# A state-space stage with two more decay buffers in SBUF, taps spread over slots, and a new schedule beside the recurrence

## Chip, cores and metric

One core of a Trainium2 chip runs the whole network in one launch. The metric is device time in microseconds, the median of three runs. Engines are named as in the profile: PE (TensorE matmul), PEld (its weight loads), DVE (VectorE), ACT (ScalarE), POOL (GpSimd), SP (the queue that issues DMAs here).

## What is computed

A network of nine stages over 32 × 113 tokens of width 256. The change touches the fourth, a bidirectional Mamba block; each direction is, after a layer norm:

```python
xz = x @ in_w.T
xh, z = jnp.split(xz, 2, axis=-1)
xc = silu(conv_b + sum(xp[:, k:k + L, :] * conv_w[:, k] for k in range(D_CONV)))   # 4 taps, xp is xh padded
proj = xc @ xproj_w.T                                                             # dt, Bm, Cm
delta = jax.nn.softplus(dt @ dt_w.T + dt_b)
deltaA = jnp.exp(jnp.einsum('bld,dn->bldn', delta, A))
deltaBu = jnp.einsum('bld,bln->bldn', delta * xc, Bm)
def step(h, inp):
    dA, dBu, c = inp
    h = dA * h + dBu
    y = jnp.einsum('bdn,bn->bd', h, c)
    return (h, y)
# scan over the sequence, then
y = (ys + xc * D_param) * silu(z)
return y @ out_w.T
```

There are 512 inner channels (4 blocks `j` of 128 partitions) and 16 states `n`.

## The kernel before

`mamba` works on groups of four batch rows (452 columns), eight groups, each with a forward and a backward pass: 16 passes, which the code calls halves. They are handed to `run` in two calls of eight, with a first call for the front of pass 0 alone and an empty pass at the end that only brings the last output out. Every engine walks the same schedule by itself; semaphores tie them.

A half has 64 slots. Slot i is state n = i // 4 and block j = ORDER[i % 4], so the blocks come as 0, 2, 1, 3. In a slot ACT writes the decay `exp(step * A)` of one block into the PSUM bank `dA(i % 2)` (L1373, `decays`), and DVE scans it with `dBu` (L1507, `recur`). Blocks 0 and 1 land in SBUF (`ssm_hs`), blocks 2 and 3 in the one PSUM bank `HS_BANK`, which DVE itself multiplies with C one slot later (L1517, `output_term`, on even slots), before the next scan may write that bank. POOL makes `dBu` for two blocks at a time, one state ahead (L1447, `input_terms`), and the C product of blocks 0 and 1 (L1456, `output_terms`), which waits for the scan of slot 4n + 2. PE adds the products up with an identity matrix (L1284, `product`), for state n − 1 in slots of state n, in the order 2, 3, 0, 1.

Since the decays alternate between two banks, `decays(i)` waits for scan i − 2. The sequences are kept apart by a zero in the first column of each row's decay, written once per half (`starts_zero`, L1579).

Beside the recurrence, in fixed slots, each half finishes the pass before (gates L1544, output product `OUT_MM` L1306, residual `RES` L1548) and prepares the next one (`front`): input product `X_MM` (L1323), conv start on ACT (`TAP`, L1391) and three taps on DVE (L1526), product for z (`Z_MM` L1330, copied by ACT at `Z_RAW`, L1398), Silu (two calls of two blocks, L1403 and L1408, each with a table load before and, L1410, after), `XP_MM` (L1337), its copies to `bc_rows` and `dt_in` (`ROWS`, L1415 and L1416) and a DMA that sends the rows out, then four times `DT_MM` (L1346), Abs, Exp, Ln on ACT (L1423, L1427, L1429) and the step on DVE (L1558), and on POOL `du` (L1463). In each half of direction 1 a layer norm for the next group comes on top (`MEAN` to `SCALE`). All these products share one PSUM bank, `XZ`: each waits until the one before has been read. An engine does `beside(hf, i)` after its own work of slot i, in program order.

Of the kernel before, what the change touches and what calls it, by code (L numbers as in the profile page):

```python
# [1117 lines left out]
def mamba(nc, h, c, params):  # L1118
# [18 lines left out]
    MEAN, CENTRE, SQUARE, VAR, RSTD, SCALE = -1, 1, 2, 4, 6, 7  # L1137
    GATE = (2, 3, 4, 5)
    OUT_MM, RES = (8, 11), (11, 14)
    X_MM = [14 + 7 * m for m in range(IB)]  # L1140
    TAP = [17 + 7 * m for m in range(IB)]
    Z_MM = [18 + 7 * m for m in range(IB)]
    Z_RAW = [21 + 7 * m for m in range(IB)]
    SILU = (31, 40)
    XP_MM, ROWS = 43, 46
    DT_MM = [47 + 4 * m for m in range(IB)]
    ABS, LOG = ([47 + k + 4 * m for m in range(IB)] for k in (2, 3))
    STEP = [50 + 4 * m for m in range(IB)]

    scratch = nc.dram_tensor("ssm_rows", [2, 2, S, GT], F32).ap()  # L1150

    with Stage(nc, "ssm_late") as sl, Stage(nc, "ssm") as st:
# [17 lines left out]
        mag = norm.square  # L1170
        bc = st.sbuf("bc", [P, RING, 2, GT])
# [16 lines left out]
        def dA(k):  # L1188
            return A_BANK[k][:, 0:GT]
# [6 lines left out]
        with nc.Block() as block:  # L1196
# [32 lines left out]
            def _(dve):  # L1229
                for k in range(2):  # L1230
                    nc.vector.memset(starts(k, 0), 0.0)
# [12 lines left out]
        def run(parts, weights_late=False):  # L1244
# [8 lines left out]
            with nc.Block(no_gpsimd_drain=True) as block:  # L1253
# [18 lines left out]
                def _(pe):  # L1272
# [14 lines left out]
                    def beside(hf, i):  # L1287
# [7 lines left out]
                        if hf.out_cols is not None and i in OUT_MM:  # L1295
# [3 lines left out]
                            else:  # L1299
                                pe.wait_ge(s["yz_done"], IB * (hf.outs + 1))  # L1300
                                if hf.norm_in is not None:
                                    pe.wait_ge(norm.ready, hf.norms + 1)
# [60 lines left out]
                def _(act):  # L1363
                    def decays(hf, i):
                        n, j = i // IB, ORDER[i % IB]
                        if i >= 2:
                            act.wait_ge(s["scan_done"], SLOTS * hf.r + i - 1)
                        elif hf.r:
                            act.wait_ge(s["starts_zero"], 2 * (hf.r - 1) + i + 1)
# [3 lines left out]
                        nc.scalar.activation(rows(dA(i % 2))[:, :, lo:lo + N - 1],  # L1373
# [3 lines left out]
                    def beside(hf, i):  # L1377
# [5 lines left out]
                        if hf.norm_in is not None and i == RSTD:  # L1383
                            act.wait_ge(norm.var_ready, hf.norms + 1)
                            nc.scalar.activation(norm.log_var[:, :], XZ[:, 0:GT], ACT.Ln, bias=c["eps"][:, 0:1]).then_inc(norm.log_ready, 1)
                            act.wait_ge(norm.log_ready, hf.norms + 1)
                            nc.scalar.activation(XZ[:, 0:GT], norm.log_var[:, :], ACT.Exp, scale=-0.5).then_inc(norm.rstd_ready, 1)
# [32 lines left out]
                        if hf.front and i in ABS:  # L1420
                            m = ABS.index(i)
                            act.wait_ge(s["dt_mm"], IB * hf.fronts + m + 1)
                            nc.scalar.activation(mag[:, m % 2, :], XZ[:, 0:GT], ACT.Abs).then_inc(s["mag_done"], 1)  # L1423
                        if hf.front and i in LOG:
                            m = LOG.index(i)
                            act.wait_ge(s["mag_done"], IB * hf.fronts + m + 1)
# [1475 lines left out]
```

## Time and profile before

| | |
|---|---|
| median of three runs | 6328.03 us |
| the runs | 6285.76, 6328.03, 6336.6 us |
| the profiled execution | 6285.76 us, its span 6284.0 us |
| busy share of the span | PE 80%, PEld 53%, DVE 58%, ACT 34%, POOL 35% |
| granted TensorE clock, mean | 0.878 |
| recurrence in `mamba` | 1511.5 to 3252 us |
| POOL `dBu` (L1447) | 512 instructions, 1065.4 us busy |
| POOL output terms (L1456) | 256 instructions, 538.3 us busy |
| DVE scans (L1507) | 1024 instructions, 1116.5 us busy |
| ACT decays (L1373) | 1024 instructions, 647.6 us busy |

The shares are averages over nine stages with different limits; for this change only the stretch of `mamba` counts. A line of the timeline gives the start, the length, engine, line and operation of an instruction (or of a run of like ones, xN), and in brackets how long its engine had stood before it and what released it. Instructions of DVE and POOL overlap the next by some hundredths of a microsecond, so the distance from start to start is less than the length.

### The profile page before, as it was taken

How to read it: one execution, taken by the hardware profiler on the slowest of the kernel's cores; microseconds unless marked ns; L12 is line 12 of the kernel's file. 1: busy time of each engine (PE TensorE's matmuls, PEld its weight loads, DVE VectorE, ACT ScalarE, POOL GpSimd, SP SyncE). 2: the span in 40 equal slices, each digit the busy share in tenths (PEclk: the TensorE clock that was granted, in tenths of full speed). 3: DMA queues.
4: the chain of work that ended last, by engine and by line, in shares of the span. 5: the costliest groups of instructions: out<-in, count | busy, mean ns of one | idle time of the engine just before them, and what ended most of it. 6: DMA issues, size and time to landing. Idle time of an engine off the chain costs nothing. (4 is left out here: it accounts for less than half of the span.)

```text
span 6284.0 us, 65221 instructions
## 1 busy us (share of the span) xinstructions
PE 5038.4 (80%) x21148; PEld 3320.6 (53%) x21148; DVE 3675.6 (58%) x7247; ACT 2136.0 (34%) x3642; POOL 2209.6 (35%) x1326
## 2 busy tenths in 40 slices
PE   7887568965888887888868875866765999999999
PEld 4565336732333333333324443853333898989899
DVE  3665211234898988989873222025554677767775
ACT  1332211103556555555632222234442222222222
POOL 1222030043999999999960000000000221122111
PEclk8767689976999999989979987988887999999999
DMA  1001123311222222222210001630001000000000
GB/s 63 0 0 43 38 69 104 98 56 58 69 72 69 69 69 65 69 69 69 69 58 0 5 0 67 251 144 0 0 0 70 2 4 4 4 3 4 4 4 4
DMA packets 154586, 290.22 MB, mean 46 GB/s; under 512 B 24422, under 2 KB 136083, under 8 KB 145521
## 3 DMA queue, kind: packets, MB, share of 16 engines
q1 hardware_dynamic: 147296, 268.70, 12.8%
q0 software_dynamic: 6144, 14.04, 0.7%
q10 hardware_dynamic: 912, 4.63, 0.2%
q8 instruction: 115, 1.88, 0.1%
q14 instruction: 119, 0.97, 0.1%
HBM read 256.65 MB, written 33.42 MB: 46 GB/s over the span
## 5 line engine op out<-in xcount | busy, mean ns | idle before, releaser
L1284 PE MATMUL ssm_ps<-ssm_hc,net_ident 128*128 128x452 f32 x2048 | 958.4, 595 | 190.6 <-DVE ssm_hc L1517 106.6
L1447 POOL TENSOR_TENSOR ssm_dBu<-ssm_du,ssm_bc 128x904 f32<-128x904 f32 x512 | 1065.4, 2103 | 14.0 <-DMA ssm_bc<-ssm_rows 11.7
L1373 ACT ACTIVATE ssm_ps<-ssm_step,ssm_decay 128x448 f32<-128x448 f32 x1024 | 647.6, 636 | 665.6 <-DVE ssm_ps L1507 433.9
L1284 PEld LDWEIGHTS ssm_ps<-ssm_hc,net_ident 128*128 128x128 f32 x2048 | 391.3, 203 | 726.8 <-issue 346.4
L2713 POOL TENSOR_TENSOR peer_hot_cols<-peer_hot_cols,peer_codesT 128x512 f32<-128x512 f32 (+1 forms) x240 | 285.7, 1191 | 1161.8 <-DVE peer_hot_cols L2729 1161.8
L1507 DVE TENSOR_TENSOR_SCAN ssm_ps<-ssm_ps,ssm_dBu 128x452 f32<-128x452 f32 x512 | 565.1, 1104 | 128.3 <-ACT ssm_ps L1373 44.1
L1507 DVE TENSOR_TENSOR_SCAN ssm_hs<-ssm_ps,ssm_dBu 128x452 f32<-128x452 f32 x512 | 551.4, 1077 | 62.7 <-ACT ssm_ps L1373 37.3
L1456 POOL TENSOR_TENSOR ssm_hc<-ssm_hs,ssm_bc 128x904 f32<-128x904 f32 x256 | 538.3, 2103 | 75.2 <-DVE ssm_hs L1507 74.9
L2623 PE MATMUL peer_ps<-peer_xn,peer_down 128*128 128x226 f32 x2048 | 453.0, 368 | 22.8 <-issue 15.6
L2638 PEld LDWEIGHTS peer_ps<-peer_hot_cols,peer_hot_rows 128*128 128x128 f32 x3616 | 437.8, 193 | 23.8 <-DVE peer_hot_rows L2726 22.4
L2726 DVE TENSOR_TENSOR peer_hot_rows<-peer_ramp,peer_codesT 128x1024 f32<-128x1024 f32 (+1 forms) x240 | 282.7, 1178 | 283.7 <-PE peer_ps L2638 253.6
L2638 PE MATMUL peer_ps<-peer_hot_cols,peer_hot_rows 128*128 128x64 f32 x3616 | 429.1, 273 | 18.5 <-DVE peer_hot_rows L2726 18.5
L2665 PE MATMUL peer_ps<-peer_hid,peer_up 128*128 128x226 f32 x2048 | 399.7, 355 | 1.5 <-DVE peer_hid L2745 1.5
L2623 PEld LDWEIGHTS peer_ps<-peer_xn,peer_down 128*128 128x128 f32 x2048 | 383.0, 195 | 28.8 <-issue 23.6
L2665 PEld LDWEIGHTS peer_ps<-peer_hid,peer_up 128*128 128x128 f32 x2048 | 390.0, 190 | 6.8 <-issue 2.1
L1517 DVE TENSOR_TENSOR ssm_hc<-ssm_ps,ssm_bc 128x452 f32<-128x452 f32 x512 | 308.4, 602 | 0.0
L2692 ACT ACTIVATE peer_hid<-peer_ps 128x452 f32<-128x452 f32 x256 | 140.1, 547 | 414.4 <-PE peer_ps L2623 414.4
L418 POOL TENSOR_TENSOR at_ex<-at_ex,at_rs 113x452 f32<-113x452 f32 x128 | 125.6, 984 | 424.3 <-DVE at_rs L470 424.3
L2685 ACT ACTIVATE peer_weight<-peer_ps 128x512 f32<-128x512 f32 (+1 forms) x240 | 144.4, 609 | 288.2 <-PE peer_ps L2638 288.2
L1072 POOL DMA_INDIRECT sh_got<-slots_out,sh_now_slot x64 | 66.0, 1031 | 488.5 <-DVE sh_now_slot L1095 471.4
L2410 POOL IOTA peer_ramp<- 128x128 f32 x1 | 0.2, 238 | 623.1 <-ACTq L2399 623.1
L1330 PE MATMUL ssm_ps<-ssm_ln_out,ssm_w_in 128*128 128x452 f32 x256 | 137.8, 670 | 94.6 <-DVE ssm_conv L1526 94.2
(424 smaller groups left out, 8334.9 us busy)
## 6 DMA issues: line engine op xcount, KB each, us to landing
ssm_bc<-ssm_rows SPq DMA_DIRECT2D x256, 452.0 KB, 3.6
ex_w<-in_l_ffn_w SPq DMA_DIRECT2D x66, 1024.0 KB, 7.6
moe_w_gu<-in_moe_gate_up SPq DMA_DIRECT2D x17, 704.0 KB
slots_in<-rt_zeros SPq DMA_DIRECT2D x17, 640.0 KB, 8.5
xp_rows_in<-slots_in SPq DMA_DIRECT2D x17, 512.0 KB
slots_out<-xp_rows_out SPq DMA_DIRECT2D x16, 512.0 KB
moe_w_dn<-in_moe_down SPq DMA_DIRECT2D x17, 384.0 KB
peer_down<-in_peer_down_t SPq DMA_DIRECT2D x1, 4096.0 KB, 16.6
```

The costliest lines, as they stand in the source:

```text
L1284: nc.tensor.matmul(Y_BANK[j][:, 0:GT], c["ident"][:, :], hc[:, q % 2, j, :], start=False, stop=(n == S - 1))\
L1373: nc.scalar.activation(rows(dA(i % 2))[:, :, lo:lo + N - 1], rows(step[hf.d][:, j, :])[:, :, lo:lo + N - 1], ACT.Exp, scale=decay[hf.d][:, ...
L1447: nc.gpsimd.tensor_tensor(dBu[:, q % 2, j:j + 2, :], du[hf.d][:, j:j + 2, :], bc[:, q % RING, 0:1, :].to_broadcast([P, 2, GT]), ALU.mult). ...
L1456: nc.gpsimd.tensor_tensor(hc[:, q % 2, 0:2, :], hs[:, q % 2, :, :], bc[:, q % RING, 1:2, :].to_broadcast([P, 2, GT]), ALU.mult).then_inc(s ...
L1507: nc.vector.tensor_tensor_scan(flow(state, hf.d), flow(dA(i % 2), hf.d), flow(dBu[:, q % 2, j, :], hf.d), 0.0, ALU.mult, ALU.add).then_inc ...
L1517: nc.vector.tensor_tensor(hc[:, q % 2, j, :], HS_BANK[:, 0:GT], bc[:, q % RING, 1, :], ALU.mult)\
L2623: mm = nc.tensor.matmul(ps[1 + i % 3][:, jj * PT:(jj + 1) * PT], down[:, m, i * J + jj, :], xn[:, m, :], start=(m == 0), stop=(m == DK - 1))
L2638: mm = nc.tensor.matmul(ps[4 + ch % HB][:, t * PB * EB:(t + 1) * PB * EB], hot_rows[:, at % HB, t, :], hot_cols[:, at % HB, t, :], start=T ...
L2665: mm = nc.tensor.matmul(ps[5 + m][:, 0:PT], w_up[:, j, m * P:(m + 1) * P], hid[:, j, :], start=(j == 0), stop=(j == EB - 1))
L2685: nc.scalar.activation(weight[:, :, :, t0:t0 + n], ps[4 + ch % HB][:, 0:n * PB * EB].rearrange("p (t b j) -> p j b t", b=PB, j=EB), ACT.Co ...
L2713: nc.gpsimd.tensor_tensor(hot_cols[:, at % HB, 0:n, :], hot_cols[:, at % HB, 0:n, :], codesT[:, 2, t0:t0 + n].unsqueeze(2).to_broadcast([P ...
L2726: nc.vector.tensor_tensor(hot_rows[:, at % HB, 0:n, :], ramp[:, :].unsqueeze(1).to_broadcast([P, n, P]), codesT[:, 0, t0:t0 + n].unsqueeze ...
```

## The change

Two spare decay buffers `dA_spare` are added in SBUF. At each of the two `SILU` slots ACT writes the decays of the next two slots into them ahead of the Silu; all other decays alternate between the two PSUM banks as before (`place`, `previous`), and the zeros of the spares are written again at slot 50. The schedule constants move: the norm from slots 1, 2, 4, 6, 7 to 1, 3, 5, 7, 9, the last two gates and the residuals by one slot, the conv start one slot earlier with its three taps in three slots in place of one, `Z_MM` a slot later, `SILU` to 30 and 41, `XP_MM` to 44 and `ROWS` to 45. Abs, Exp and Ln of a block run in one slot, 48 + 4m, where Abs was in 49 + 4m and the others in 50 + 4m. The norm's root goes to SBUF (`norm.rstd`, written by `scalar_root`, read by `vector_scale`) in place of `XZ`, and the first output product waits for `norm.log_ready` in place of `norm.ready`.

```diff
-    MEAN, CENTRE, SQUARE, VAR, RSTD, SCALE = -1, 1, 2, 4, 6, 7
-    GATE = (2, 3, 4, 5)
-    OUT_MM, RES = (8, 11), (11, 14)
+    MEAN, CENTRE, SQUARE, VAR, RSTD, SCALE = -1, 1, 3, 5, 7, 9
+    GATE = (2, 3, 5, 6)
+    OUT_MM, RES = (8, 11), (10, 13)
     X_MM = [14 + 7 * m for m in range(IB)]
-    TAP = [17 + 7 * m for m in range(IB)]
-    Z_MM = [18 + 7 * m for m in range(IB)]
+    TAP = [16 + 7 * m for m in range(IB)]
+    CONV = [15 + 7 * m for m in range(IB)]
+    Z_MM = [19 + 7 * m for m in range(IB)]
     Z_RAW = [21 + 7 * m for m in range(IB)]
-    SILU = (31, 40)
-    XP_MM, ROWS = 43, 46
+    SILU = (30, 41)
+    XP_MM, ROWS = 44, 45
     DT_MM = [47 + 4 * m for m in range(IB)]
-    ABS, LOG = ([47 + k + 4 * m for m in range(IB)] for k in (2, 3))
+    SOFTPLUS = [48 + 4 * m for m in range(IB)]
     STEP = [50 + 4 * m for m in range(IB)]
+    SPARE_ZERO = 50
+
+    ahead = {i + 1 + k: 2 + k for i in SILU for k in range(2)}
+    place, previous, taken = [], [], {}
+    for i in range(SLOTS):
+        where = ahead[i] if i in ahead else (i - sum(j < i for j in ahead)) % 2
+        place.append(where)
+        previous.append(taken.get(where))
+        taken[where] = i
+    zeroed = {2: -2, 3: -2, place[SLOTS - 2]: -1, place[SLOTS - 1]: 0}
...
+        dA_spare = st.sbuf("dA_spare", [P, 2, GT])
...
         def dA(k):
-            return A_BANK[k][:, 0:GT]
+            return A_BANK[k][:, 0:GT] if k < 2 else dA_spare[:, k - 2, :]
...
                                 if hf.norm_in is not None:
-                                    pe.wait_ge(norm.ready, hf.norms + 1)
+                                    pe.wait_ge(norm.log_ready, hf.norms + 1)
...
-                        if i >= 2:
-                            act.wait_ge(s["scan_done"], SLOTS * hf.r + i - 1)
+                        if previous[i] is not None:
+                            act.wait_ge(s["scan_done"], SLOTS * hf.r + previous[i] + 1)
                         elif hf.r:
-                            act.wait_ge(s["starts_zero"], 2 * (hf.r - 1) + i + 1)
+                            act.wait_ge(s["starts_zero"], 4 * hf.r + zeroed[place[i]])
...
                         if hf.norm_in is not None and i == RSTD:
-                            act.wait_ge(norm.var_ready, hf.norms + 1)
-                            nc.scalar.activation(norm.log_var[:, :], XZ[:, 0:GT], ACT.Ln, bias=c["eps"][:, 0:1]).then_inc(norm.log_ready, 1)
-                            act.wait_ge(norm.log_ready, hf.norms + 1)
-                            nc.scalar.activation(XZ[:, 0:GT], norm.log_var[:, :], ACT.Exp, scale=-0.5).then_inc(norm.rstd_ready, 1)
+                            norm.scalar_root(nc, act, c["eps"], hf.norms + 1)
...
-                        if hf.front and i in ABS:
-                            m = ABS.index(i)
-                            act.wait_ge(s["dt_mm"], IB * hf.fronts + m + 1)
+                        if hf.front and i in SOFTPLUS:
+                            m = SOFTPLUS.index(i)
+                            at = IB * hf.fronts + m + 1
+                            act.wait_ge(s["dt_mm"], at)
                             nc.scalar.activation(mag[:, m % 2, :], XZ[:, 0:GT], ACT.Abs).then_inc(s["mag_done"], 1)
-                        if hf.front and i in LOG:
-                            m = LOG.index(i)
-                            act.wait_ge(s["mag_done"], IB * hf.fronts + m + 1)
+                            act.wait_ge(s["mag_done"], at)
...
                     for hf in halves:
                         for i in range(SLOTS):
-                            if hf.rec:
+                            if hf.rec and i not in ahead:
                                 decays(hf, i)
+                            if hf.rec and i in SILU:
+                                decays(hf, i + 1)
+                                decays(hf, i + 2)
                             beside(hf, i)
...
                         if hf.norm_in is not None and i == SCALE:
-                            dve.wait_ge(norm.rstd_ready, hf.norms + 1)
-                            nc.vector.tensor_tensor(norm.out[:, :, :], norm.centred[:, :, :],
-                                                    XZ[:, 0:GT].unsqueeze(1).to_broadcast([P, DK, GT]), ALU.mult).then_inc(norm.ready, 1)
+                            norm.vector_scale(nc, dve, hf.norms + 1)
...
-                        if i in TAP:
-                            for t in range(1, TAPS):
-                                tap(hf, TAP.index(i), t)
+                        for m in range(IB):
+                            if CONV[m] < i < CONV[m] + TAPS:
+                                tap(hf, m, i - CONV[m])
...
-                                if i >= SLOTS - 2:
-                                    dve.wait_ge(s["scan_done"], SLOTS * hf.r + i + 1)
-                                    nc.vector.memset(starts(i % 2, 1 - hf.d), 0.0).then_inc(s["starts_zero"], 1)
+                                freed = {SPARE_ZERO: (2, 3), SLOTS - 2: (place[SLOTS - 2],), SLOTS - 1: (place[SLOTS - 1],)}.get(i, ())
+                                for k in freed:
+                                    dve.wait_ge(s["scan_done"], SLOTS * hf.r + taken[k] + 1)
+                                    nc.vector.memset(starts(k, 1 - hf.d), 0.0).then_inc(s["starts_zero"], 1)
```

`scalar_root` (L122) does the same Ln and Exp with the result in `self.rstd`; `vector_scale` (L139) multiplies `centred` with it.

## Rows read from the trace of the kernel before

**Rows 1.** Busy time by stretch (length; PE, PEld, DVE, ACT, POOL; PEclk, DMA, GB/s).

```profile
1625.00:1734.00 109.00, 88.74 (x204) 37.71 (x204) 98.14 (x122) 62.33 (x97) 102.61 (x50) 0.95 0.22 69
1734.00:1842.00 108.00, 93.16 (x204) 39.80 (x204) 96.59 (x120) 60.37 (x94) 102.84 (x51) 0.89 0.22 70
```

**Rows 2.** Waits of POOL in the recurrence: us in total, times, longest.

```profile
POOL ssm_hc L1456 <- DVE ssm_hs L1507: 74.9, 39, 2.9
POOL ssm_dBu L1447 <- DMA ssm_bc<-ssm_rows: 11.7, 2, 6.8
```

**Rows 3.** Timeline of POOL: start us, us, engine line op [idle before <-releaser].

```profile
1705.38 2.10 POOL L1456 TENSOR_TENSOR ssm_hc<-ssm_hs,ssm_bc 128x904 f32<-128x904 f32 x1
...
1711.56 2.09 POOL L1456 TENSOR_TENSOR ssm_hc<-ssm_hs,ssm_bc 128x904 f32<-128x904 f32 x1
```

**Rows 4.** Timeline of DVE, slots without beside operations.

```profile
1699.04 0.60 DVE L1517 TENSOR_TENSOR ssm_hc<-ssm_ps,ssm_bc 128x452 f32<-128x452 f32 x1
1699.77 1.11 DVE L1507 TENSOR_TENSOR_SCAN ssm_ps<-ssm_ps,ssm_dBu 128x452 f32<-128x452 f32 x1
1700.79 1.07 DVE L1507 TENSOR_TENSOR_SCAN ssm_hs<-ssm_ps,ssm_dBu 128x452 f32<-128x452 f32 x1
```

**Rows 5.** Timeline of ACT around the first Silu of a half.

```profile
1674.83 1.28 ACT L1403 ACT_TABLE_LOAD   x1
...
1679.24 1.20 ACT L1373 ACTIVATE ssm_ps<-ssm_step,ssm_decay 128x448 f32<-128x448 f32 x2
```

**Rows 6.** Timeline of DVE around both Silus of that half.

```profile
1679.97 1.10 DVE L1507 TENSOR_TENSOR_SCAN ssm_hs<-ssm_ps,ssm_dBu 128x452 f32<-128x452 f32 x1 [1.74 <-ACT ssm_ps L1373]
...
1689.72 2.10 DVE L1526 SCALAR_TENSOR_TENSOR ssm_conv<-ssm_ps,ssm_conv_w,ssm_conv 128x448 f32<-128x448 f32 x3
1691.74 1.09 DVE L1507 TENSOR_TENSOR_SCAN ssm_ps<-ssm_ps,ssm_dBu 128x452 f32<-128x452 f32 x1
...
1697.03 1.11 DVE L1507 TENSOR_TENSOR_SCAN ssm_ps<-ssm_ps,ssm_dBu 128x452 f32<-128x452 f32 x1 [2.70 <-ACT ssm_ps L1373]
```

**Rows 7.** Timeline of PE and ACT: XP_MM, and the copy behind it.

```profile
1698.11 3.21 PE L1337 MATMUL ssm_ps<-ssm_xc,ssm_w_xp 128*48 128x452 f32 x8 [1.18 <-ACT ssm_z L1398]
...
1702.47 0.52 ACT L1415 ACTIVATE ssm_bc_rows<-ssm_ps 32x452 f32<-32x452 f32 x1
```

**Rows 8.** Timeline of all engines: Exp, Ln, a step, the next DT_MM.

```profile
1604.62 0.57 ACT L1427 ACTIVATE ssm_ln_square<-ssm_ln_square 128x452 f32<-128x452 f32 x1
...
1605.22 0.67 ACT L1429 ACTIVATE ssm_step<-ssm_ln_square,ssm_one 128x452 f32<-128x452 f32 x1
...
1606.78 0.62 DVE L1558 SCALAR_TENSOR_TENSOR ssm_step<-ssm_ps,ssm_step 128x452 f32<-128x452 f32 x1
...
1607.45 1.02 PE L1346 MATMUL ssm_ps<-ssm_dt_in,ssm_w_dt 17*128 17x452 f32 x2 [0.64 <-DVE ssm_step L1558]
```

**Rows 9.** Timeline of PE in an even half: the two OUT_MM.

```profile
1963.98 3.20 PE L1306 MATMUL ssm_ps<-ssm_yz,ssm_w_out 128*128 128x452 f32 x8
...
1969.29 3.20 PE L1306 MATMUL ssm_ps<-ssm_yz,ssm_w_out 128*128 128x452 f32 x8
```

**Rows 10.** Timeline in the first attention: DVE and POOL side by side, twice.

```profile
91.81 1.10 DVE L135 TENSOR_TENSOR at_ln_centred<-net_h,at_ps 128x904 f32<-128x904 f32 x1
91.94 0.94 POOL L418 TENSOR_TENSOR at_ex<-at_ex,at_rs 113x452 f32<-113x452 f32 x1 [43.26 <-DVE at_rs L470]
...
113.42 1.08 DVE L142 TENSOR_TENSOR at_ln_out<-at_ln_centred,at_ln_rstd 128x904 f32<-128x904 f32 x1
...
113.59 1.72 POOL L418 TENSOR_TENSOR at_ex<-at_ex,at_rs 113x452 f32<-113x452 f32 x1 [1.80 <-DVE at_rs L470]
```

**Rows 11.** Timeline in the last stage: the same compare alone, and beside POOL.

```profile
4901.46 1.23 DVE L2726 TENSOR_TENSOR peer_hot_rows<-peer_ramp,peer_codesT 128x1024 f32<-128x1024 f32 x1 [1.49 <-PE peer_ps L2638]
...
4980.05 1.05 POOL L2713 TENSOR_TENSOR peer_hot_cols<-peer_hot_cols,peer_codesT 128x512 f32<-128x512 f32 x1 [0.63 <-DVE peer_hot_cols L2729]
...
4980.40 1.78 DVE L2726 TENSOR_TENSOR peer_hot_rows<-peer_ramp,peer_codesT 128x1024 f32<-128x1024 f32 x1 [0.43 <-PE peer_ps L2638]
```

More of the change, by code:

```diff
@@ L1229, in _ @@
             def _(dve):
-                for k in range(2):
+                for k in range(4):
                     nc.vector.memset(starts(k, 0), 0.0)
@@ L1372, in decays @@
                         lo = 1 if hf.d == 0 else 0
-                        nc.scalar.activation(rows(dA(i % 2))[:, :, lo:lo + N - 1],
+                        nc.scalar.activation(rows(dA(place[i]))[:, :, lo:lo + N - 1],
                                              rows(step[hf.d][:, j, :])[:, :, lo:lo + N - 1], ACT.Exp,
@@ L1419, in beside @@
                                 .then_inc(s["row_sent"], 16)
-                        if hf.front and i in ABS:
-                            m = ABS.index(i)
-                            act.wait_ge(s["dt_mm"], IB * hf.fronts + m + 1)
+                        if hf.front and i in SOFTPLUS:
+                            m = SOFTPLUS.index(i)
+                            at = IB * hf.fronts + m + 1
+                            act.wait_ge(s["dt_mm"], at)
                             nc.scalar.activation(mag[:, m % 2, :], XZ[:, 0:GT], ACT.Abs).then_inc(s["mag_done"], 1)
-                        if hf.front and i in LOG:
-                            m = LOG.index(i)
-                            act.wait_ge(s["mag_done"], IB * hf.fronts + m + 1)
+                            act.wait_ge(s["mag_done"], at)
                             nc.scalar.activation(mag[:, m % 2, :], mag[:, m % 2, :], ACT.Exp, scale=-1.0).then_inc(s["ea_done"], 1)
-                            act.wait_ge(s["ea_done"], IB * hf.fronts + m + 1)
+                            act.wait_ge(s["ea_done"], at)
                             nc.scalar.activation(step[f][:, m, :], mag[:, m % 2, :], ACT.Ln, bias=one[:, 0:1]).then_inc(s["sp_done"], 1)
@@ L1506, in recur @@
                                 dve.wait_ge(s["hc_pool"], q - 1)
-                        nc.vector.tensor_tensor_scan(flow(state, hf.d), flow(dA(i % 2), hf.d), flow(dBu[:, q % 2, j, :], hf.d),
+                        nc.vector.tensor_tensor_scan(flow(state, hf.d), flow(dA(place[i]), hf.d), flow(dBu[:, q % 2, j, :], hf.d),
                                                      0.0, ALU.mult, ALU.add).then_inc(s["scan_done"], 1)
```

## The prediction

> **What bounds the kernel now.** I read the page first: four fifths of the span lie outside the stage that the change touches, so only `mamba`, from 1440 to 3262 us, can move. Its recurrence is 16 halves of 64 slots. Busy time by stretch shows for two of them that GpSimd (POOL) works 94 and 95% of the time, VectorE (DVE) 90 and 89%, ScalarE (ACT) 57 and 56% [rows 1]. I call a half with a norm in it odd (7 of them), the others even. The two stretches are such halves, 109 and 108 us long; over all of them it is about 109.2 from one half's first output term to the next's in odd, and 107.8 in even halves. The waits of POOL come next: 74.9 us at output terms for a scan of DVE, 11.7 for a DMA that the change leaves alone [rows 2]. The timeline of POOL gives 6.18 us for one state (two input terms and one output term), 2.06 each [rows 3]. A half is 16 × 6.18 + 2 × 2.06 for `du`, 103.1 with two hand-overs. POOL waits for the rest, nearly all of it at the output terms of states 8 and 10.
>
> Why there: DVE needs 1.02 from an even-block scan (PSUM out) to the next, and 0.99 + 0.73 past an output term, 2.74 per pair [rows 4]. From slot 1 to the step at slot 62, with the 4.4 us that POOL then needs to hand over, that is 89.6 us a half. To this come the beside operations: three taps in a row take 2.02 [rows 6], 1.8 to 2.0 each time and 7.6 in four; a lone operation costs its length less 0.08 (0.52 to 0.6) behind a PSUM scan, and about 0.33 behind an output term, where 0.21 of it fills the 0.73. Centre and scale are 1.0 each, the gates 1.7, the residuals 0.9, the steps 1.0. DVE alone so needs 102.8 in odd, 100.8 in even halves: as much as POOL. Then ACT leaves it. At `SILU` it loads a table, does two Silus and loads the table back, 4.41 us [rows 5], and with two `dA` banks DVE stands 1.74 and 2.70 us [rows 6]. These two stalls are POOL's waits.
>
> **The change, part by part.** *Spread taps.* Twelve lone taps, six on odd slots (0.59) and six on even (0.37): 5.8 instead of 7.6. DVE alone: 101.0 and 99.0.
>
> *Two spare `dA`.* ACT does three decays, then Silu. At slot 30, counted from scan 28: scan 28 ends at 1.12, three decays, the conv start and 4.4 of Silu follow, decay 33 is there at 8.6; DVE with taps 30 to 32 arrives at 8.5. The stall of 1.74 is gone. At slot 41, counted from scan 39: decays to 2.9, Silu to 7.3, but `Z_RAW` of the fourth block now stands behind Silu (0.43), and decay 44 is there at 8.4 where DVE arrives at 7.1: 1.4 remain of 2.70.
>
> *XP_MM at 44, ROWS at 45.* `XP_MM` waits for that `Z_RAW` (7.9) and takes 3.21 [rows 7], to 11.1. ACT now waits for it one slot earlier, copies twice (0.52 and as much) and only then does decay 46, at 12.9. DVE would be at 11.2: a new stall of 1.7. Queued behind ACT's wait are all decays.
>
> *Softplus in one piece, a slot after DT_MM.* Step m ends 2.13 after its slot's scan, DT_MM m+1 waits for it (one bank, `XZ`) and takes 1.02. ACT waits for DT_MM in slot 52 + 4m with decay 53 + 4m behind it, and then does Abs, Exp and Ln, 0.60 apart [rows 8], 1.77 in all. Decay 53 is ready 5.6 after scan 50, DVE arrives at 4.8. A stall of 0.85, three times a half (the first DT_MM is early enough). Before, one decay stood between Abs and Exp and hid this.
>
> *RES a slot earlier, a gate a slot later.* From the first OUT_MM to the second it is 5.31 on PE, and that takes 3.20 [rows 9]: `RES` 1 cannot start before 8.5 after the first OUT_MM, which now waits for the gate of slot 6 and starts 4.45 after scan 6. DVE is at `RES` 1 after 11.6 without waits: 1.4 of stall in even halves. In odd ones the variance lies behind one more product: 0.4 at slot 8, 0.85 at `RES` 1. Dropping the wait for `norm.ready` is worth nothing there, since the gate comes later.
>
> *What becomes of it without more:* odd 101.0 + 0.4 + 0.85 + 0.1 + 1.4 + 1.7 + 2.5 = 107.9, even 99.0 + 1.4 + 0.1 + 1.4 + 1.7 + 2.5 = 106.1; about 22 us less over 16 halves, not 75.
>
> *Operands that leave PSUM.* `dA_spare` lies in SBUF, and `vector_scale` reads the root from SBUF, where a PSUM bank was read before. No DVE instruction of this stage had two SBUF inputs; now four scans a half have (slots 31, 32, 42, 43), and in odd halves the scale too. Elsewhere in this trace such pairs meet. A centring with one PSUM input beside a POOL multiply: POOL takes 0.94. The scale with two SBUF inputs beside the same multiply: POOL takes 1.72, as if it began when DVE was done; seven such pairs look alike [rows 10]. The other way round, a DVE compare that begins 0.35 into a POOL multiply takes 1.78 and not 1.23 [rows 11]. So the two exclude each other, a whole instruction at a time, and here POOL is never free. The Trainium skill (SBUF — State Buffer, "Who interferes with whom") has this as a rule that speaks against the edit: a VectorE instruction with two SBUF inputs contends with a GpSimd one that reads SBUF, and the later fully blocks. Without such a lock the sum would be the −22 us above; with it, the one below.
>
> The price: POOL loses 1.07 for each of the four scans (and 1.0 for the scale), 103.1 + 4.3 = 107.4 in even and 108.5 in odd halves. That alone eats the gain. DVE waits up to 2.06 for POOL's current instruction: at slot 31 by POOL's phase 0.2 (odd) or 1.0 (even), at slot 32 about 1.5, since POOL starts its next one as scan 31 ends and runs 2.06 while DVE has 0.6 of tap. At 42 and 43 as much, but there the stall for decays 44 and 46 (3.1 together) covers it. The scale waits about 1.4, in place of the 0.85. DVE: odd 107.9 + 0.5 + 1.7 − 0.1 = 110.0; even 106.1 + 2.4 = 108.5. Bounds of the wait: nothing, or two POOL instructions more, if POOL's queue wins each time; I take one, since in rows 10 and 11 the one that waited went next.
>
> **Sum.** Six odd halves × 0.85 = 5, six even × 0.7 = 4, half 0 nothing, half 7 (end of a run) 1.5, half 8 1.3, half 15, which has no taps and is POOL's alone, 4: +16 us. The same account made for before falls 0.8 short of the even halves; for what it misses I add 0.4 on 14 halves, 5 us. Prologue and tail keep their order: nothing. +21 us on the profiled execution's 6285.76 (span 6284.0) is 6307. That run was the lowest of three; the mean of the three is 6316.8 and their median 6328.03, and I add to the mean: 6338. About 1% (63 us) is what can be told from no change.
>
> **Rivals.** *A, the change does what it says:* the stalls at slots 45 and 52 to 61 do not come, and the lock does not bite. POOL is then the bound at 103.1, and nearly all its waits go: −75, 6242. For it speaks that 74.9 us hang on two stalls [rows 2, 6]; against it, each chain above adds up from rows, and rows 10. 0.05. *B, no lock but the new stalls:* −22, 6295. For it: no scan stands in rows 10 and 11, only other two-input operations. Against it: both kinds there behave alike. 0.12. *C, the other side:* DVE asks while POOL's instructions overlap by 0.04, and is passed over until POOL must wait for a scan itself: two instructions, 4.1, more at slot 31 and 2 at the scale. It decides from 4 us a half, as 15 × 4 is 60: 6400 to 6425. Nothing in the trace shows back-to-back POOL instructions against such a DVE one. 0.2. *The forecast,* with both lock and stalls, 0.63; its own range, by phases of 0 to 2 us a half, 6290 to 6375.
>
> **How the numbers follow.** The range reaches from B, somewhat below, to the near edge of C: 6278 to 6400. Faster by over 1% is A alone, 0.05; slower by over 1% is most of C and a tail of the forecast, 0.17; the rest, 0.78.
>
> **What would show it.** Right: in the changed trace scans with SBUF `dA` last 1.5 to 3 us instead of 1.1, or POOL multiplies beside them 3.1 instead of 2.1; ACT waits for `XP_MM` at `bc_rows` and three times a half for DT_MM; DVE waits for ACT at slots 44, 46, 53, 57, 61 and no longer at 32; POOL still waits for DVE, most of it now at states 11 to 15. The halves are 108 to 110 us. Wrong: POOL records all at 2.1 and back to back (A), scans at 1.1 with halves near 107 (B), or scans of over 4 us (C).

## The result, and the profile after

The changed kernel takes 6419.5 us (median of five runs, 6391.96 to 6430.81), the kernel before 6328.03 (five runs): the ratio is 1.0156 [1.0132, 1.0181], slower by over 1%. The prediction, 6338 in 6278 to 6400, with 0.17 for this side, was wrong. The profiled run took 6388.95, its span is 6387.2; on both sides the profiled run is the fastest of its kernel. From the first to the last scan of the recurrence it is 1825.4 us, before 1732.3. Those 93.1 us are the change; the other 10 us of the span's difference lie in stages that it doesn't touch, of which an attention stage came out 26 longer, a later one 13 longer and one 28 shorter.

From one half's first output term to the next's, without the halves at the ends of the two calls (0, 7, 8 and 15), the odd halves take 113.3 us on the mean (before 109.1, predicted 110.0), the even ones 115.3 (107.8; 108.5); five of these six even ones take 116. An odd and an even half of after in the view of busy time by stretch, which answers [rows 1]:

```profile
2085.00:2198.00 113.00, 92.49 (x210) 39.34 (x209) 104.20 (x125) 62.60 (x97) 106.69 (x51) 0.94 0.21 66
1969.00:2085.00 116.00, 89.47 (x201) 37.73 (x200) 104.08 (x123) 60.53 (x94) 103.97 (x51) 0.91 0.21 65
```

VectorE (DVE) shows 6 to 8 us more of busy time for the same work, GpSimd (POOL) up to 4: instructions that last longer. Which ones, the view of one tile shows, with shortest, median and longest duration in ns:

```profile
L1519 DVE TENSOR_TENSOR_SCAN ssm_ps<-ssm_dA_spare,ssm_dBu x32: 2202/2660/8458, 1563.7 to 3309.6; 128x452 f32<-128x452 f32 x32
L1519 DVE TENSOR_TENSOR_SCAN ssm_hs<-ssm_dA_spare,ssm_dBu x32: 1069/1924/2701, 1569.7 to 3307.5; 128x452 f32<-128x452 f32 x32
```

A scan with its decay in PSUM takes 1.07 to 1.11 [rows 4]. The waits of POOL in the recurrence, against [rows 2] (us in total, times, longest), and under them those of ScalarE (ACT) for products:

```profile
POOL ssm_hc L1468 <- DVE ssm_hs L1519: 89.4, 66, 4.1
POOL ssm_du L1475 <- DVE ssm_step L1568: 38.8, 28, 3.2
POOL ssm_dBu L1459 <- DVE ssm_ps L1519: 7.8, 7, 1.1
...
ACT ssm_ln_square L1434 <- PE ssm_ps L1359: 75.6, 45, 2.4
...
ACT ssm_z L1408 <- PE ssm_ps L1343: 40.5, 45, 2.7
ACT ssm_bc_rows L1425 <- PE ssm_ps L1350: 34.5, 15, 2.3
```

The wait that the change was to remove is larger, 89.4 us and not 74.9, and POOL's `du`, which waits for the last steps, adds 38.8 where it was 5.5. The three lines of ACT are the softplus, `Z_RAW` and `ROWS` waits.

The dearest single place is slot 31 of an even half. The timeline of DVE (start us, us, engine line op, in brackets the idle time before and its releaser):

```profile
2021.00 0.67 DVE L1538 SCALAR_TENSOR_TENSOR ssm_conv<-ssm_ps,ssm_conv_w,ssm_conv 128x448 f32<-128x448 f32 x1
2021.59 6.01 DVE L1519 TENSOR_TENSOR_SCAN ssm_ps<-ssm_dA_spare,ssm_dBu 128x452 f32<-128x452 f32 x1
...
2028.09 2.70 DVE L1519 TENSOR_TENSOR_SCAN ssm_hs<-ssm_dA_spare,ssm_dBu 128x452 f32<-128x452 f32 x1
...
2037.45 1.10 DVE L1519 TENSOR_TENSOR_SCAN ssm_hs<-ssm_ps,ssm_dBu 128x452 f32<-128x452 f32 x1 [1.81 <-ACT ssm_ps L1386]
```

and that of POOL beside it:

```profile
2018.33 4.21 POOL L1459 TENSOR_TENSOR ssm_dBu<-ssm_du,ssm_bc 128x904 f32<-128x904 f32 x2
2022.44 2.14 POOL L1468 TENSOR_TENSOR ssm_hc<-ssm_hs,ssm_bc 128x904 f32<-128x904 f32 x1
2024.49 2.14 POOL L1459 TENSOR_TENSOR ssm_dBu<-ssm_du,ssm_bc 128x904 f32<-128x904 f32 x1
2027.74 2.09 POOL L1459 TENSOR_TENSOR ssm_dBu<-ssm_du,ssm_bc 128x904 f32<-128x904 f32 x1 [1.11 <-DVE ssm_ps L1519]
2033.96 2.09 POOL L1468 TENSOR_TENSOR ssm_hc<-ssm_hs,ssm_bc 128x904 f32<-128x904 f32 x1 [4.13 <-DVE ssm_hs L1519]
```

The scan asks at 2021.6, 1.2 into the second of the two POOL instructions of the first line. That one ends at 2022.5, but POOL then does two more, and the scan has its 1.0 us only from 2026.6, when POOL itself has to wait for it. The same slot in an odd half, DVE and then POOL:

```profile
2139.69 2.82 DVE L1519 TENSOR_TENSOR_SCAN ssm_ps<-ssm_dA_spare,ssm_dBu 128x452 f32<-128x452 f32 x1
...
2139.45 2.10 POOL L1468 TENSOR_TENSOR ssm_hc<-ssm_hs,ssm_bc 128x904 f32<-128x904 f32 x1
2141.51 5.72 POOL L1459 TENSOR_TENSOR ssm_dBu<-ssm_du,ssm_bc 128x904 f32<-128x904 f32 x2
```

Here it asks 0.24 in, goes when that instruction ends, and the pair of POOL instructions behind it takes 5.72 in place of 4.15: each has 0.8 more in its record, the time for which DVE held it off. Below, a scan is "served" when it goes at the end of the POOL instruction that runs as it asks, and "passed over" when POOL starts at least one more first. In half 15 the scan lasts 8.46: three passed it.

The stall of 1.81 at 2037.45 (slot 35) was in no sum. It comes from TensorE (PE):

```profile
2031.36 1.88 PE L1297 MATMUL ssm_ps<-ssm_hc,net_ident 128*128 128x452 f32 x2 [9.20 <-DVE ssm_hc L1529]
2033.03 3.22 PE L1343 MATMUL ssm_ps<-ssm_ln_out,ssm_w_in 128*128 128x452 f32 x4
...
2044.61 1.78 PE L1343 MATMUL ssm_ps<-ssm_ln_out,ssm_w_in 128*128 128x452 f32 x4 [1.13 <-DVE ssm_conv L1538]
```

While DVE waited, PE stood for 9.2 us. After that `Z_MM` takes 3.22, the other three of the half 1.78. ACT waits for it in `Z_RAW` with two decays queued behind, and DVE waits for those. Busy time by stretch, while PE stood and while that `Z_MM` ran (PEclk is third from the end):

```profile
2022.00:2031.00 9.00, 0.16 (x1) 0.00 (x0) 9.00 (x4) 3.85 (x5) 6.72 (x4) 0.72 0.00 0
2031.00:2037.00 6.00, 5.64 (x9) 2.77 (x10) 4.51 (x6) 1.35 (x3) 3.04 (x2) 0.56 0.24 77
```

The granted clock is 0.56, near the lower of the two levels, where a busy stretch such as the 21 us ahead of slot 31 in the odd half has 1.00. In most odd halves PE stood 5.66, this `Z_MM` takes 2.3 to 2.4, and slot 35 costs 1.0. Over the whole recurrence slot 35 costs 22.6 us.

But a slow `Z_MM` is not new. In the kernel before, that of this block takes 2.90 to 3.19 in seven of the halves, behind a shorter idle time; PE in one of them, and the granted clock there:

```profile
1785.93 2.96 PE L1330 MATMUL ssm_ps<-ssm_ln_out,ssm_w_in 128*128 128x452 f32 x4 [2.21 <-DVE ssm_conv L1526]
...
1786.00:1789.00 3.00, 2.89 (x4) 0.89 (x4) 1.39 (x2) 2.32 (x4) 3.00 (x2) 0.56 0.00 0
```

There slot 35 has its plain 1.0 us in every half, since the product starts after scan 31 and ACT reads it at slot 35. The change gives `Z_MM` a later slot and leaves `Z_RAW` in its own, and the product now starts after scan 34. This lost distance lets a slow product reach DVE: run 10 below, with the old slots and with exclusions, has such products of up to 3.38 us and no stall at slot 35. No run moved `Z_MM` alone.

### The profile page after: what moved, and what is told of

It is laid out like the page before. It is cut to its first block and busy times, and to the rows that moved or that the text cites. A ratio compares the mean times of both kernels' runs of the same rounds, so it can differ in the third digit from the quotient of the medians.

```text
span 6387.2 us, 65263 instructions
## 1 busy us (share of the span) xinstructions
PE 5081.8 (80%) x21148; PEld 3347.0 (52%) x21148; DVE 3776.1 (59%) x7281; ACT 2136.6 (33%) x3642; POOL 2244.7 (35%) x1326
## 5 line engine op out<-in xcount | busy, mean ns | idle before, releaser
L1297 PE MATMUL ssm_ps<-ssm_hc,net_ident 128*128 128x452 f32 x2048 | 989.2, 610 | 288.6 <-DVE ssm_hc L1529 236.7
L1459 POOL TENSOR_TENSOR ssm_dBu<-ssm_du,ssm_bc 128x904 f32<-128x904 f32 x512 | 1098.9, 2167 | 21.3 <-DMA ssm_bc<-ssm_rows 11.2
L1386 ACT ACTIVATE ssm_ps<-ssm_step,ssm_decay 128x448 f32<-128x448 f32 x960 | 597.7, 633 | 639.5 <-DVE ssm_ps L1519 406.9
L1519 DVE TENSOR_TENSOR_SCAN ssm_ps<-ssm_ps,ssm_dBu 128x452 f32<-128x452 f32 x480 | 528.9, 1102 | 115.2 <-ACT ssm_ps L1386 56.4
L1468 POOL TENSOR_TENSOR ssm_hc<-ssm_hs,ssm_bc 128x904 f32<-128x904 f32 x256 | 538.9, 2105 | 89.6 <-DVE ssm_hs L1519 89.4
L1519 DVE TENSOR_TENSOR_SCAN ssm_hs<-ssm_ps,ssm_dBu 128x452 f32<-128x452 f32 x480 | 517.3, 1078 | 56.4 <-ACT ssm_ps L1386 32.1
```

Source lines behind the costliest of these rows:

```text
L1297: nc.tensor.matmul(Y_BANK[j][:, 0:GT], c["ident"][:, :], hc[:, q % 2, j, :], start=False, stop=(n == S - 1))\
L1386: nc.scalar.activation(rows(dA(place[i]))[:, :, lo:lo + N - 1], rows(step[hf.d][:, j, :])[:, :, lo:lo + N - 1], ACT.Exp, scale=decay[hf.d] ...
L1459: nc.gpsimd.tensor_tensor(dBu[:, q % 2, j:j + 2, :], du[hf.d][:, j:j + 2, :], bc[:, q % RING, 0:1, :].to_broadcast([P, 2, GT]), ALU.mult). ...
L1468: nc.gpsimd.tensor_tensor(hc[:, q % 2, 0:2, :], hs[:, q % 2, :, :], bc[:, q % RING, 1:2, :].to_broadcast([P, 2, GT]), ALU.mult).then_inc(s ...
L1519: nc.vector.tensor_tensor_scan(flow(state, hf.d), flow(dA(place[i]), hf.d), flow(dBu[:, q % 2, j, :], hf.d), 0.0, ALU.mult, ALU.add).then_ ...
```

## Experiments

Recurrence times below are from the first to the last scan of the profiled run; of before 1732.3, of after 1825.4. A slot's pitch is the distance from its scan's start to the next scan's.

**1 and 2. Take the exclusion away, keep everything else.** First for the spare scans, then for the scale too.

```diff
+                nc.vector.memset(HS_BANK[:, GT:GT + 1], 0.5)
...
-                        nc.vector.tensor_tensor_scan(flow(state, hf.d), flow(dA(place[i]), hf.d), flow(dBu[:, q % 2, j, :], hf.d),
+                        term = HS_BANK[:, GT:GT + 1].to_broadcast([P, GT]) if place[i] >= 2 else flow(dBu[:, q % 2, j, :], hf.d)
+                        nc.vector.tensor_tensor_scan(flow(state, hf.d), flow(dA(place[i]), hf.d), term,
...
-                            norm.vector_scale(nc, dve, hf.norms + 1)
+                            dve.wait_ge(norm.rstd_ready, hf.norms + 1)
+                            dve.wait_ge(norm.centred_ready, hf.norms + 1)
+                            nc.vector.tensor_tensor(norm.out[:, :, :], norm.centred[:, :, :],
+                                                    HS_BANK[:, GT:GT + 1].unsqueeze(1).to_broadcast([P, DK, GT]), ALU.mult).then_inc(norm.ready, 1)
```

> The changed kernel, but the four scans a half that read a spare decay take their second input from one PSUM column instead of dBu in SBUF (so their states are not the recurrence's; all waits stay). Theory 1, DVE and POOL exclude each other when DVE has two SBUF inputs: scans at slots 31, 32, 42 and 43 go back to 1.1 us, the wait of ACT behind Z_MM at slot 35 goes too, halves fall from 112.8 and 115.9 to about 108.4 (odd) and 106.1 (even), the time to about 6315. Theory 2, the schedule alone costs the time: halves stay over 112, the time over 6395.

> As the run before, and the norm's scale too takes its second input from a PSUM column (the norm's output is not the norm's). No DVE instruction of the stage then has two SBUF inputs. Theory 1: odd halves about 107.9, even 106.1, the time about 6310. Theory 2: over 6390.

Measured: ratio to before 1.0041 [1.0021, 1.0061] and 1.0036 [1.0011, 1.0061]; recurrence 1752.7 and 1749.5. With a single SBUF input the same scans at the same slots take 1.07 to 1.11, and slot 31 falls from 3.3 or 6.5 to 1.57. So the two SBUF inputs cost 75.9 of the 93.1 us. What is left, 17.2 us, is slower than before and not faster: the other parts don't pay either. The times that I expected, 6315 and 6310, were too low, and the stall of slot 35 does not go as I had written: it still costs 9.0 us in run 2 (22.6 in the changed kernel), since `Z_MM` takes 2.7 us or more there in ten halves.

**3 and 4. The old order on ACT: with the exclusion, and without it.**

```diff
-    XP_MM, ROWS = 44, 45
+    XP_MM, ROWS = 43, 46
...
-    SOFTPLUS = [48 + 4 * m for m in range(IB)]
+    ABS, LOG = ([47 + k + 4 * m for m in range(IB)] for k in (2, 3))
```

> The changed kernel with XP_MM and ROWS at 43 and 46 and Abs and Ln in slots 49 + 4m and 50 + 4m again; spares, taps and all else as changed. Theory 1 (the account by slots): the waits of DVE at slots 46, 53, 57 and 61 go, 1.0 + 3 x 0.95 us a half, halves about 109 (odd) and 111.5 (even), about 60 us less than the change, 6360. Theory 2 (all of the loss is the exclusion of DVE and POOL, and these waits lie beside it): no difference beyond 10 us.

> The same, and the four spare scans and the scale take their second input from a PSUM column (states and norm are not the real ones). This is the change without both costs. If the two costs are all that stands between the change and what it was to bring, POOL becomes the bound: halves 103.2 to 105, the time 6245 to 6285. If a third cost is left, halves stay at 107 or more and the time over 6300.

Measured: 1.0076 [1.005, 1.0101] with the exclusion, recurrence 1776.3; without it 0.9899 [0.9858, 0.994], 1675.6. The stalls at slots 45, 52, 56 and 60 are gone in both. Old order and no exclusion together leave POOL with these waits in the recurrence:

```profile
POOL ssm_hc L1471 <- DVE ssm_hs L1523: 20.7, 36, 1.7
POOL ssm_dBu L1462 <- DMA ssm_bc<-ssm_rows: 12.8, 2, 8.0
```

74.9 has become 20.7, and a half takes 104.9 and 104.3: near the 103.1 at which POOL would be the bound. So what is left of the change, two decays ahead of the Silu, spread taps and the other moved slots, brings 56.7 us (how much each of them was not separated), and two costs turn it over: the exclusion (100.7 us without the other, 75.9 beside it) and the new order on ACT (73.9 and 49.1, from the same four recurrences). They overlap by 25 us. A kernel that has neither cost and computes the true states was not tried.

**5 and 6. Everything but the spare buffers, and the spare buffers alone in the kernel before.** The edit of the first:

```diff
-    ahead = {i + 1 + k: 2 + k for i in SILU for k in range(2)}
+    ahead = {}
```

> The changed kernel with two decay banks in PSUM only, all slots where the change has them. Theory 1: DVE waits about 2.6 us for ACT at slot 31 and 2.5 at slot 42, none at slots 44 and 46, still 0.9 at slots 53, 57 and 61; halves 110.4 (odd) and 108.1 (even), the time about 6340, so the spares themselves cost time. Theory 2: the spares save what they cover, and without them the halves are over 116 and the time over 6440.

> The kernel before with only the two spares (slots 32, 33, 41, 42; zeros at slot 50), every other slot and the scale as before. Theory 1: the ACT stalls of 1.74 and 2.70 go, but the four scans wait 1 to 5 us each pair for POOL and POOL for them: halves 110 to 114, the time 6350 to 6410. Theory 2: the stalls go and nothing comes for it: halves 104 to 105, the time about 6270.

Measured: everything but the spares 1.0186 [1.014, 1.0232], recurrence 1847.4, 22.0 longer than in the whole change (the intervals of the two ratios overlap). The 6340 of my theory for it was wrong: the spread taps no longer stand beside the Silu's stalls, which are 5.38 and 3.61 of pitch at slots 30 and 41, and slot 35 is 2.2 to 2.92, which costs 26.0 us in all, with no exclusion anywhere. The spares alone in the kernel before: 1.0025 [1.0002, 1.0047], recurrence 1744.7; the 6350 to 6410 of theory 1 was too high. The stalls at slots 31 and 40 shrink from 4.84 and 4.29 to 3.02 and 1.72, and come back at slots 32 and 33 (2.89 and 2.12 in odd halves, 5.50 at 32 in even ones, where POOL passes DVE over again) and 41 (2.7).

**7 and 8. The spread taps alone, in the kernel before: for blocks 0, 1 and 3, and for blocks 0 and 1 only.**

```diff
-    TAP = [17 + 7 * m for m in range(IB)]
+    TAP_AT = [(17, 18, 19), (24, 25, 26), (31, 31, 31), (37, 38, 39)]
...
```

(and, in the second, `(38, 38, 38)` for the last block; `Z_MM`, `Z_RAW` and the next `X_MM` up to two slots later)

> The kernel before with the taps of blocks 0, 1 and 3 in three slots each (17 to 19, 24 to 26, 37 to 39), those of block 2 together at slot 31, where they cover the first Silu; Z_MM at 20, 27, 32, 40, Z_RAW at 22, 29, 35, 42, X_MM at 14, 22, 29, 35. No spares. A lone tap costs 0.58 on odd and 0.39 on even slots against 1.8 to 2.0 for three: 1.3 us less of DVE a half, and DVE is what POOL waits for: 15 to 20 us less than before, 6305 to 6310. If the lost cover at slot 41 takes it back: no difference.

> The kernel before with the three taps of blocks 0 and 1 alone spread over three slots each (slots 17 to 19 and 24 to 26); those of blocks 2 and 3 stay together, where they cover part of the wait for ACT at slots 32 and 41. If the run with all four blocks spread lost its saving by that lost cover (0.80 and 1.01 us more at the two slots against some 1.8 us saved), DVE here needs about 0.9 us a half less and the waits at slots 31 and 40 stay at 4.84 and 4.29: 15 x 0.9 = 13 us less, 6305 to 6320, ratio about 0.998. If POOL takes it back at its hand-overs, the time is that of before, ratio 0.999 to 1.001.

Measured: 1.0014 [0.9995, 1.0033] and 0.9999 [0.9989, 1.0009]. The taps get cheaper as priced (slot 17 from 3.02 to 1.59, slots 18 and 19 up by 0.37 and 0.55), but with three blocks spread (not four, as the second expectation has it) slots 31 and 40 grow from 4.84 and 4.29 to 5.64 and 5.30. With two spread slot 40 keeps its 4.29, but slot 31 still grows to 5.65, and nothing is gained: recurrence 1732.2 for 1732.3. My reading is that DVE comes earlier to slot 31 and waits there for what it saved; 0.81 comes back of the 1.0 that two spread blocks save. The 6305 to 6310 for the first and the 6305 to 6320 for the second missed, and neither beats the kernel before.

**9. All decays in SBUF, in the kernel before.**

```diff
-            return A_BANK[k][:, 0:GT]
+            return dA_sb[:, k, :]
```

> The kernel before with both decay buffers in SBUF, so that all 64 scans of a half have two SBUF inputs (the computation is whole). Theory 1, a scan and a POOL multiply exclude each other for their whole length: DVE and POOL take turns, a half costs at least 103 + 64 x 1.0 = 167 us and up to 190, the time 7250 to 7600; the lengths of the scans show when DVE is passed over. Theory 2, only reads that fall together slow each other a little: halves under 125, the time under 6600.

Measured: 7250.85 us, 1.1475 [1.1415, 1.1535]. The scans in the view of that tile, and POOL's groups (busy us, mean ns | idle before and what ended it):

```profile
L1508 DVE TENSOR_TENSOR_SCAN ssm_hs<-ssm_dA_sb,ssm_dBu x512: 1066/2396/2968, 1555.3 to 4203.4; 128x452 f32<-128x452 f32 x171
...
L1448 POOL TENSOR_TENSOR ssm_dBu<-ssm_du,ssm_bc 128x904 f32<-128x904 f32 x512 | 1436.7, 2823 | 30.0 <-DVE ssm_ps L1508 16.6 <-DMA ssm_bc<-ssm_rows 11.0 <-POOL ssm_du L1464 2.4
L1457 POOL TENSOR_TENSOR ssm_hc<-ssm_hs,ssm_bc 128x904 f32<-128x904 f32 x256 | 571.7, 2233 | 453.4 <-DVE ssm_hs L1508 453.4
```

One line costs 925 us: median scan 2.2 to 2.4 and not 1.07 to 1.11, mean `dBu` 2.82 and not 2.10, while no scan is over 2.98. Where every scan contends, the two engines take turns and no scan is passed over. So why at slot 31?

**10 and 11. One SBUF decay buffer for seven, and for nine scans a half,** at other places.

```diff
+    PAIRED = (5, 12, 21, 28, 37, 46, 55)
+    place = [2 if i in PAIRED else i % 2 for i in range(SLOTS)]
```

> The kernel before, with one decay buffer in SBUF used by seven scans a half (slots 5, 12, 21, 28, 37, 46, 55), so that a scan with two SBUF inputs meets POOL at different phases and after different numbers of undisturbed POOL instructions. Theory P, the phase decides: a scan that asks within some 0.6 us of the start of a POOL instruction goes at its end (records of 2.0 to 3.0 us), one that asks 0.75 us or more in, with the next POOL instruction ready, is passed over (records of 5 to 8.5 us), and the two kinds part by phase alone. Theory Q, history decides: only a scan that comes after 20 or more POOL instructions back to back is passed over; here an SBUF pair comes every 7 to 9 slots (some 4 to 6 POOL instructions), so that no record is over 3 us. Time: POOL loses 7 x 1.07 = 7.5 us a half, 103.1 + 7.5 = 110.6, against the 109.2 and 107.8 of before, so by Q 6350 to 6410 us; by P each scan passed over costs some 4 us more, and with two or three a half 6450 to 6560.

> The same with nine scans a half at other places (slots 8, 11, 15, 22, 26, 35, 44, 51, 58), which gives other phases and shorter stretches of undisturbed POOL instructions (2 to 6). P: records part by phase, under 3 us up to some 0.6 us into a POOL instruction, over 5 us from 0.75 us in where POOL's next instruction is ready; where it waits for a semaphore, late requests are served too. Q: none over 3 us. Time: POOL loses 9 x 1.07 = 9.6 us a half, 112.7, so by Q 6380 to 6450 us; by P 4 us more for each one passed over, 6450 or more.

Measured: 6384.75 and 6429.56 us, one run each (before 6326.77). Of the 256 such scans none lasts over 3.01 us:

```profile
L1512 DVE TENSOR_TENSOR_SCAN ssm_ps<-ssm_dA_one,ssm_dBu x64: 1095/1799/2980, 1528.1 to 3326.6; 128x452 f32<-128x452 f32 x64
L1512 DVE TENSOR_TENSOR_SCAN ssm_hs<-ssm_dA_one,ssm_dBu x48: 1156/2589/2940, 1537.9 to 3312.2; 128x452 f32<-128x452 f32 x48
```

They ask at every phase, also 0.75 to 1.9 us in, with POOL's next instruction ready, and last what the running one still needs and 0.97 more (0.93 still to run: 1.89; 1.98: 2.94). Both times lie in the ranges of theory Q. Theory P, the phase alone, is out.

**12. One exclusion more, to break POOL's run.** The changed kernel, with one more SBUF decay in the halves without a norm.

```diff
+    EXTRA = 22
+    def bank(hf, i):
+        return 2 if i == EXTRA and hf.norm_in is None else place[i]
```

> The changed kernel with one more decay in SBUF, at slot 22, in the halves without a norm alone: one more scan that must exclude POOL. So far every scan with an SBUF decay that came after at most 16 POOL instructions back to back went at the end of the current one, at every phase, and every one that came after 24 of them and 1.2 us into one was passed over. Theory Q, the undisturbed run of POOL is what passes DVE over: the extra scan is itself behind some 13 to 18 POOL instructions and goes within one (1.1 to 3.0 us), and so breaks the run; the scan of slot 31 in these halves, now behind 5 or 6 of them, falls from 6.0 to under 3.0 us. These halves, 116 us, lose 3 us there and pay some 1.5 for the extra pair: 113 to 115, and the time is 6395 to 6415, a kernel made faster by one exclusion more. Rival: slot 31 itself (its place among the taps, its phase) is the cause. Then its record stays at 5.5 to 6.0, the extra pair comes on top, halves of 117, and the time is 6425 to 6440.

Measured: 1.0148 [1.0118, 1.0177], recurrence 1825.2. The two scans of one half:

```profile
2050.55 4.14 DVE L1523 TENSOR_TENSOR_SCAN ssm_hs<-ssm_dA_spare,ssm_dBu 128x452 f32<-128x452 f32 x1
...
2068.21 2.82 DVE L1523 TENSOR_TENSOR_SCAN ssm_ps<-ssm_dA_spare,ssm_dBu 128x452 f32<-128x452 f32 x1
```

The scan of slot 31 falls from 6.0 to 2.83 or less in every one of these halves, as the theory of the undisturbed run has it; the rival, slot 31 itself, is out. But the extra scan at slot 22 is now the first after 16 or 17 POOL instructions, and is itself passed over, by one POOL instruction in seven halves and two in the first (4.11 to 5.76); in half 8 it comes after two and is served (2.49). I had put it within one. The pitch of slot 22 grows by 3.1, that of slot 31 shrinks by 3.2, and the time stays. Slot 35 stays at 2.91 in six of these halves too, though PE now stands only 4.8 us before that `Z_MM`, which still takes 3.22: the passing over is not what slows it.

All 521 such scans of the changed kernel and of runs 3, 6, 10, 11 and 12 together; 488 of them asked while POOL was in an instruction. These by how many instructions POOL had done back to back when DVE asked, and by how far POOL was into the running one:

| POOL instructions in a row | asked | scans | passed over |
|---|---|---|---|
| up to 9 | at any time | 437 | 0 |
| 16 to 26 | 0.3 us in or less | 26 | 5 |
| 16 to 26 | 0.47 us in or later | 25 | 25 |

In all 30 cases the scan goes only when POOL has nothing ready and waits for DVE itself. Nothing lies between 10 and 15, so where it begins is open, and why early requests mostly go is too.

## Why the prediction was wrong

**Right, by its own steps.** *Operands that leave PSUM:* 62 of the 64 scans with the spares last 1.9 us and more, POOL's records beside them 2.88; the Trainium skill's rule (SBUF — State Buffer, "Who interferes with whom"), that DVE with two SBUF inputs and GpSimd reading SBUF lock each other out for whole instructions, agrees with this trace and with run 9. That the later one is the one that blocks, as the prediction has it, does not hold at slot 31 of the even halves: the two POOL instructions that begin at 2022.44 and 2024.49 came later than the scan and went first. Without the two inputs (runs 1 and 2) the scans are back at 1.07 to 1.11. *Spread taps:* a lone tap adds 0.37 to slot 30 and 0.55 to slot 39, predicted 0.37 and 0.59. *The stalls at 42 to 46:* predicted 3.1 (1.4 and 1.7); without exclusion the pitches of slots 43 and 45 are 1.4 and 1.7 over 1.02. That this stall covers the exclusion of slots 42 and 43 holds within 0.4: slots 42, 43 and 45 take 6.95 together in twelve halves of the changed kernel and 7.29 in two, 6.91 without exclusion. *`RES` in even halves:* 0.5 and 1.0 of stall in slots 10 and 13 (their pitch less that in odd halves), predicted 1.4 together; in odd halves the 0.4 at slot 8 did not come. *The scale* waits 1.6, predicted 1.4. *Slot 32:* 1.1 and 1.5 over the run without exclusion, predicted 1.5.

**The step that failed** is the wait for the exclusion at slot 31: "by POOL's phase 0.2 (odd) or 1.0 (even)", and "I take one, since in rows 10 and 11 the one that waited went next". Over run 2 it costs 1.7 in odd and 4.9 in even halves. In odd ones only the phase was off: DVE asks 0.24 after a POOL instruction's start, where I had it 0.2 ahead of the end. In even ones the rule was: rows 10 and 11 show POOL with an idle time before its instruction, and none shows it after 24 in a row. That is rival C's mechanism, "passed over until POOL must wait for a scan itself", with its price, 4.1, at this slot (3.9 more than I took), and C's 6400 to 6425 holds the result. At the scale, where C had 2 more, it did not happen: the record is 2.71, one wait. That C's time holds the result is in part luck: C had 4 us in each of 15 halves, 60 in all, where fifteen POOL instructions of 2.05 us passed DVE in seven halves, about 31; slot 35, which C did not have either, gave much of the rest. C was named with 0.2 because nothing in the trace showed that case; rows of another case were given the decision.

**Terms that were missing.** Slot 35: mostly 1.0 in odd and 1.9 in even halves, 22.6 us in all. The prediction puts no price on the later slot of `Z_MM`, and gives no reason why it should cost nothing. It costs because a slow `Z_MM` now stands right ahead of ACT's `Z_RAW`; slow ones are in the kernel before too, without a stall. The exclusion adds to it (9.0 us without it in run 2, 22.6 with it), but isn't needed for it: run 5 has none, and 26.0. I had followed who waits for DVE as far as POOL, and not to PE and ACT. Softplus: 0.95 each and not 0.85, with about 0.7 more for the first of the three in most even halves, where the product of six ahead of its `DT_MM` takes PE 4 us (2.54 in odd ones).

**The size of the two.** The account had 21 us, the recurrence grew by 93.1. All waits at slot 31 together are 52 us over run 2, where the forecast had about 8 (0.2 and 1.0 by halves); with the 22.6 of slot 35 that is an estimate of 66 of the 72 us that were missed.

Added to the predicted halves: odd 110.0 + 1.5 (slot 31) − 0.8 (slots 32 and 8) + 1.0 + 0.3 + 0.2 (scale) = 112.2, measured 113.3; even 108.5 + 3.9 + 1.9 + 0.3 + 0.6 = 115.2, measured 116 in the five where two POOL instructions pass DVE, and 112.1 in half 2 and 114.4 in half 8 (the first of a call), where none does.

**Rival B's sum,** −22 us without exclusion, is missed as well, by some 40: run 2 measured +17 in the recurrence. Most of it is seen. Slot 35 costs 9.0. And in five halves (0, 5, 7, 9 and 11) slot 52 has a pitch of 5.04 in place of 2.67; DVE, PE and ACT there:

```profile
2187.49 1.11 DVE L1521 TENSOR_TENSOR_SCAN ssm_ps<-ssm_ps,ssm_dBu 128x452 f32<-128x452 f32 x1 [3.45 <-POOL ssm_dBu L1460]
...
2178.28 4.89 PE L1298 MATMUL ssm_ps<-ssm_hc,net_ident 128*128 128x452 f32 x6 [1.71 <-DVE ssm_hc L1531]
2183.10 1.87 PE L1360 MATMUL ssm_ps<-ssm_dt_in,ssm_w_dt 17*128 17x452 f32 x2
...
2186.78 1.18 ACT L1387 ACTIVATE ssm_ps<-ssm_step,ssm_decay 128x448 f32<-128x448 f32 x2
```

The bracket names POOL, which finished last, but only just: the decay for this scan was ready at 2187.40 and `dBu` at 2187.42, and in the other four halves they lie as close, 0.01 to 0.03 us apart. A faster POOL would have gained nothing. So it is the softplus stall once more, made dearer by PE: the product of six takes 4.89 us (2.54 in most odd halves of the changed kernel) and `DT_MM` 1.87 (1.02). Slot 52 costs 15.1 us over 2.67 in the whole recurrence. With slot 35 and the 0.1 by which each of the 45 softplus stalls was too small, that is an estimate of 29 of the 40 us, if no stall hides another; the rest is open, and so is what makes PE slow in these halves and not in others.

**Rival A** fails on both of its conditions. Its price was near in the time (with both met, run 4 takes 6252 us, A had 6242), less so in the recurrence, where A's 75 us stand against 56.7.

## What to carry to other kernels

Before an operand of a VectorE instruction moves from PSUM to SBUF, count its SBUF inputs: the second one makes it wait for whole GpSimd instructions and hold them off; only where GpSimd stood, as for 33 of the 521 such scans here, did it cost nothing (1.07 to 1.11 us). If GpSimd runs without a break, take the price at its bound (until GpSimd itself must wait), not at one instruction. And where a stall is taken out of a schedule tuned around it, look at what it covered, at what each new wait has queued behind it, and at how far each product still stands ahead of its reader: here the waits of the new order on ScalarE cost more (73.9 us) than the rest would have brought (56.7).

## What the hardware showed that I had not expected

- DVE is passed over by ready GpSimd instructions, up to three of them (8.46 us for a 1.11 us scan), in 30 of 51 cases after 16 or more of them in a row, and never in 437 cases after up to 9; when both contend all the time no scan is passed over (run 9).
- A record of either engine includes its wait for the other: a POOL multiply held off by a scan shows 2.88 and not 2.10. Busy shares rise with contention: DVE's busy time grew by 6 to 8 us a half with no work added.
- The same product on PE takes from 1.68 to 3.38 us with the granted clock: behind the waiting DVE `Z_MM` took 3.22 us and not 1.78, after 9.2 us of idle time and after 4.8 (run 12); in odd halves mostly 2.35 after 5.7; in the kernel before 2.96 after 2.2. What decides between these is not settled. Whether it costs anything is decided by how far ahead of its reader the product stands.
